# Early gather of the first 16 batches, and a sixth stage for the second dense layer, in a fused attention, expert and graph kernel

**Trace summary.** How to read it: one execution, slowest core, us unless ns; L and a number is a source line. 1 busy time by engine, 2 the same in 40 slices (tenths; PEclk the granted TensorE clock), 3 DMA queues, 4 the chain that set the end, 5 groups by cost and what they waited for, 6 DMA issues and landing times. The chain is left out here.

```text
span 1126.0 us, 25114 instructions
## 1 busy us (share of the span) xinstructions
PE 978.4 (87%) x7932; PEld 821.5 (73%) x7980; DVE 741.5 (66%) x2234; ACT 674.2 (60%) x1670; POOL 478.4 (42%) x474
## 2 busy tenths in 40 slices
PE   1688998998999999999999924899999998559998
PEld 1577887887677789999999922666666665349997
DVE  4678888886551045555545523488898896569998
ACT  4445665655333446666656612688888887467773
POOL 2545664652064554444400046677767722011111
PEclk9879998998899999999999966999999999769999
DMA  7900100011614127777666411111111100001111
GB/s 201 373 3 35 44 37 28 38 40 67 171 63 134 50 89 207 202 210 202 184 174 177 138 47 47 33 34 29 33 31 31 34 5 1 0 1 37 30 38 47
DMA packets 91705, 94.14 MB, mean 84 GB/s; under 512 B 16336, under 2 KB 69712, under 8 KB 90448
## 3 DMA queue, kind: packets, MB, share of 16 engines
q1 hardware_dynamic: 71936, 50.40, 14.3%
q10 hardware_dynamic: 11472, 25.63, 8.3%
q0 software_dynamic: 8192, 16.79, 5.1%
HBM read 52.54 MB, written 33.96 MB: 77 GB/s over the span
## 5 line engine op out<-in xcount | busy, mean ns | idle before, releaser
L1548 POOL DMA_INDIRECT g_y<-slot_rows_out,slots x128 | 129.2, 1010 | 144.5 <-SPq L1977 92.9
L1283 POOL DMA_INDIRECT slot_rows_in<-xn_all,slots x128 | 127.1, 993 | 139.0 <-DMA slot_rows_in<-xn_all,slots 95.5
L1170 ACT ACTIVATE s_hT<-s_hp,expert 128x256 f32<-128x256 f32 x284 | 111.6, 475 | 54.9 <-PE s_hp L1161 54.5
L1183 PE MATMUL s_yp<-w_experts,s_hT 128*128 x1136 | 138.3, 276 | 0.0
L1183 PEld LDWEIGHTS s_yp<-w_experts,s_hT 128*128 128x128 f32 x1136 | 133.2, 193 | 0.0
L1191 DVE TENSOR_TENSOR xnT_all<-s_yp,expert 128x256 f32<-128x256 f32 x71 | 30.1, 425 | 118.0 <-PE s_yp L1183 118.0
L489 DVE SCALAR_TENSOR_TENSOR l_mi<-l_sbc,mT 128x512 bf16<-128x512 f32 x128 | 84.5, 670 | 6.5 <-PE l_sbc L480 5.6
L1159 PE MATMUL s_hp<-e_xh,e_wh 128*128 128x256 f32 x284 | 86.7, 305 | 0.0
L1082 ACT ACTIVATE s_hT<-s_hp,b_shared 128x512 f32<-128x512 f32 x64 | 44.0, 687 | 65.6 <-PE s_hp L1065 64.1
L1161 PE MATMUL s_hp<-e_xh,e_wl 128*128 128x256 f32 x284 | 80.8, 284 | 0.0
L1160 PE MATMUL s_hp<-e_xl,e_wh 128*128 128x256 f32 x284 | 80.7, 284 | 0.0
(11 more groups left out here) (322 smaller groups left out, 2646.3 us busy)
## 6 DMA issues: line engine op xcount, KB each, us to landing
expert<-expert_rows ACTq DMA_DIRECT2D x65, 322.0 KB, 3.3
slot_rows_in<-zeros SPq DMA_DIRECT2D x9, 1024.0 KB, 11.6
xnT_all<-slot_rows_in SPq DMA_DIRECT2D x71, 128.0 KB, 2.9
slot_rows_out<-xnT_all SPq DMA_DIRECT2D x71, 128.0 KB, 2.5
xn_all<-l_xr SPq DMA_DIRECT2D x16, 256.0 KB, 2.3
xnT_all<-l_rT SPq DMA_DIRECT2D x16, 256.0 KB, 2.3
out_dram<-f_ot SPq DMA_DIRECT2D x16, 256.0 KB, 2.3
w_experts<-in_L_ffn_W2p_dram SPq DMA_DIRECT2D x8, 256.0 KB, 3.7
```

What stands on the lines that cost most here:

```text
L1170: nc.scalar.activation(hT[q % 2][:, c, :], hp[:, c, 0:TILE], ACT.Gelu, bias=wt[q][:, F + c:F + c + 1]).then_inc(s["h_ok"], 1)
L1183: ins = pe.matmul(yp[q % 2][:, h * D:(h + 1) * D], hT[q % 2][:, c, h * P:(h + 1) * P], w2, start=(c == 0 and h == 0), stop=(c == FC - 1), ...
L1283: pool.indirect_dma_start(k.rows_in, bass.IndirectOffsetOnAxis(ap=k.slots[:, c, b:b + 1], axis=0), k.xn[:, b, :], None).then_inc(scattered ...
L1548: pool.indirect_dma_start(y_slot[c][:, b, :], None, k.rows_out, bass.IndirectOffsetOnAxis(ap=k.slots[:, c, b:b + 1], axis=0))\
```

**Timings so far.**

- time before, median of 3 runs: 1120.74 us (1118.97 to 1123.56)
- profiled execution: 1127.73 us, its span 1126.0 us
- granted TensorE clock, mean over the span: 0.942
- busy: TensorE, VectorE, ScalarE, GpSimd: 978.4, 741.5, 674.2, 478.4 us
- TensorE busy, 650 to 720 us (before the slots are full): 32.64 us
- TensorE busy, 740 to 760 us: 18.75 us
- granted clock, 660 to 680 us and 740 to 760 us: 0.50 and 1.00
- DMA share, 28 to 56 us, 400 to 500 us, 740 to 760 us: 0.97, 0.65, 0.13

**Reference program.**

```python
# second block: experts
shared = gelu(x @ W1s + b1s) @ W2s + b2s
rw = softmax(x @ Wr); topw, topi = top_k(rw, 2); topw = topw / sum(topw)
h = gelu(einsum('bsd,edf->bsef', x, W1p) + b1p)
priv = einsum('bsef,efd->bsed', h, W2p) + b2p
return shared + einsum('bsed,bse->bsd', priv, mask)      # mask: topw at topi
# third block: graph
def _gat(inp, adj_mask, W, a):
    h = inp @ W
    f1, f2 = h @ a[:F_, 0], h @ a[F_:, 0]
    e = leaky_relu(f1[:, :, None] + f2[:, None, :], 0.2)
    if adj_mask is not None:
        e = where(adj_mask[None] > 0, e, NEG_INF)
    return elu(einsum('bij,bjf->bif', softmax(e, axis=2), h))
out = relu(x @ mlp1_w + mlp1_b)                          # 128 -> 256
residual = out
out = elu(_gat(relu(out), None, W_fc, a_fc)) + residual
out = relu(out @ mlp2_w + mlp2_b)                        # 256 -> 128, "the second dense layer"
residual = out
out = elu(_gat(relu(out), adj, W_hand, a_hand)) + residual
return relu(out)
```

**Modification.**

1. Rows of batches 0 to 15 (groups 0 to 3) are gathered by GpSimd in the expert block, once it has scattered its rows. It waits until `y_ok` says that the last tile that holds a row of the chunk (8 batches) has been stored; that tile is found by new small VectorE instructions and a transpose in the routing part, and read as a register.
2. The gathered rows land in `xn_all` and in free rows of `xnT_all`, which stay allocated through the graph block, in place of the two buffers `g_y`.
3. `rows_out` is zeroed in DRAM during the first block, with nine DMAs of at most 1 MB issued between the stores of its groups.
4. In the graph block the second dense layer with its ReLU becomes a stage of its own (`r`), one slot after the residual: the stages n, a, b, c, r, d, e work on groups g+5, g+4, g+3, g+2, g+1, g and g-1, so there is one slot more. GpSimd gathers groups 4 to 15, from the slots -2 to 8 on.
5. In TensorE's slot `pe_c_dense` stands behind `pe_a_transpose` and ahead of `pe_b_f2`, where it stood behind `pe_a_dense`. In VectorE's slot `dve_e_out` stands ahead of `dve_c_max`; in ScalarE's slot `act_c_r2` stands behind `act_b_sum`.

The diff, cut to its core (what is left out allocates buffers, transposes `last_of`, and moves the counts of some waits by one group, as in `pe_b_h1`):

```diff
--- before.py
+++ after.py
@@ -810,8 +810,13 @@
                 for c in range(k.zero_dmas):
                     sp.dma_start(rows[:, 2048 * c:2048 * c + 2048], k.zeros[:]).then_inc(k.slots_zeroed, 16)
                 sp.wait_ge(k.slots_zeroed, 16 * k.zero_dmas)
+                rows = k.rows_out.rearrange("(p n) d -> p (n d)", p=P)
                 for g in range(GROUPS):
                     sp_keep(sp, g)
+                    if g < k.zero_dmas:
+                        some = rows[:, 2048 * g:min(2048 * g + 2048, rows.shape[1])]
+                        sp.dma_start(some, k.zeros[:, 0:some.shape[1]]).then_inc(k.out_zeroed, 16)
+                sp.wait_ge(k.out_zeroed, 16 * k.zero_dmas)
                 sp.wait_ge(s["xr_kept"], 16 * GROUPS)
                 sp.wait_ge(s["rT_kept"], 16 * GROUPS)
...
@@ -933,6 +939,12 @@
 CHUNKS = BATCHES // CHUNK
 FAR = 1000.0
 USED = 4096.0
+GATHERED_EARLY = 2
+
+
+def slot_rows(k, c, b):
+
+    return k.xn[:, b, :] if c == 0 else k.xnT[:, (b + 2 * AHEAD * TILE // P) % BATCHES, :]
 
 
...
@@ -1286,6 +1306,23 @@
                 for c in range(TOPK):
                     pool.wait_ge(scattered[c], 16 * BATCHES)
                 pool.memset(pool_fence[:, CHUNKS - 1:CHUNKS], 0.0).then_inc(s["arrived"], 1)
+
+                pool.wait_ge(s["table"], 1)
+                for n in range(TOPK * CHUNK * EC):
+                    b, c = n // TOPK, n % TOPK
+                    if n % (TOPK * CHUNK) == 0:
+                        at = b // CHUNK
+                        stored = pool.value_load(last_at[at:at + 1, 0:1], min_val=1 + U, max_val=TILES + U)
+                        pool.wait_ge(s["y_ok"], stored)
+                        pool.tensor_tensor(gather_fence[:, at:at + 1], k.ones[:, 0:1], k.ones[:, 0:1], ALU.mult)
+                    wait(pool, early[c], 16 * b)
+                    if n % IN_A_ROW == 0:
+                        wait(pool, early[1 - c], 16 * b)
+                    pool.indirect_dma_start(
+                        slot_rows(k, c, b), None, k.rows_out,
+                        bass.IndirectOffsetOnAxis(ap=k.slots[:, c, b:b + 1], axis=0)).then_inc(early[c], 16)
+                for c in range(TOPK):
+                    pool.wait_ge(early[c], 16 * CHUNK * EC)
 
             @block.scalar
             def _(act):
...
@@ -1423,6 +1460,12 @@
                 dve.tensor_scalar(payload[:, 0:EXPERTS, 0], em8[here], float(EXPERTS), None, ALU.add)
                 dve.tensor_tensor(payload[:, 0:EXPERTS, 1], tile_at[:], place[:], ALU.subtract)
                 dve.tensor_copy(payload[:, 0:EXPERTS, 2], needs[:])
+                fold(dve.tensor_scalar(after_place[:], place[:], float(1 + U), None, ALU.add))
+                fold(dve.scalar_tensor_tensor(holds[:], counts[here, 128:128 + EC * EXPERTS]
+                                              .rearrange("p (c e) -> p c e", e=EXPERTS), j_start[here],
+                                              after_place[:].unsqueeze(1).to_broadcast([J, EC, EXPERTS]),
+                                              ALU.is_gt, ALU.mult))
+                dve.tensor_reduce(last_of[:], holds[:], AX.X, ALU.max)
                 fold(dve.scalar_tensor_tensor(marked[:], valid[:], -FAR, place[:], ALU.mult, ALU.add))
                 dve.tensor_tensor(is_tile[:, 0:EXPERTS], marked[:].unsqueeze(2).to_broadcast([J, EXPERTS, TILES]),
                                   tile_far[here].unsqueeze(1).to_broadcast([J, EXPERTS, TILES]), ALU.is_equal)\
...
@@ -1437,6 +1480,8 @@
                 fold(dve.tensor_reduce(fold_1[:], fold_p1, AX.X, ALU.add))
                 dve.wait_ge(s["tab_ps"], 1)
                 dve.tensor_copy(k.tile_table[:, 0:TILES], counts[0:3, 184:184 + TILES])
+                fold(dve.tensor_reduce(last_f[:], counts[0:EC, 16:16 + J], AX.X, ALU.max))
+                dve.tensor_copy(last_at[:], last_f[:])
                 dve.wait_ge(k.experts_loaded, 16 * k.expert_dmas)
                 b2 = k.b_experts[:, :, FC:FC + D]
                 dve.tensor_tensor(b2, b2, k.b2_shared[:].unsqueeze(1).to_broadcast([P, EXPERTS, D]), ALU.add)\
...
@@ -1461,6 +1506,9 @@
                 dve_shared_add(dve, GROUPS - 1, 1)
                 dve_xT(dve, 0, 1)
                 tiles(dve_slot, dve)
+                for q in range(U):
+                    dve.wait_ge(out[q], 16 * len(range(q, TILES, U)))
+                dve.memset(store_fence[:], 0.0).then_inc(s["y_ok"], U)
 
 
 H1, FD = 2, 2 * D
...
@@ -1491,7 +1539,7 @@
             return ctx.enter_context(nc.semaphore("g_" + name))
 
         G4 = [P, GB, P]
-        y_slot = [sb(f"y{c}", [P, BATCHES, D]) for c in range(TOPK)]
+        FIRST = GATHERED_EARLY * CHUNK // GB
         st, fence, lnv = sb("st", [P, GB, 6]), sb("fence", [P, 1]), sb("lnv", [P, GB])
         mv = [sb(f"mv{p}", [P, GB, 2]) for p in range(2)]
         st4, mv4, fence4 = sb("st4", [P, GB, 6]), sb("mv4", [P, GB, 2]), sb("fence4", [P, 1])
@@ -1539,23 +1587,24 @@
 
         def pool_gather(pool, g, which):
 
+            later = g - FIRST
             for n in which:
                 b, c = g * GB + n // TOPK, n % TOPK
                 if n < TOPK:
-                    wait(pool, gathered[1 - g % 2][c], 16 * GB * ((g + 1) // 2))
+                    wait(pool, gathered[1 - g % 2][c], 16 * GB * ((later + 1) // 2))
                 else:
-                    wait(pool, gathered[g % 2][c], 16 * (GB * (g // 2) + n // TOPK))
-                pool.indirect_dma_start(y_slot[c][:, b, :], None, k.rows_out,
+                    wait(pool, gathered[g % 2][c], 16 * (GB * (later // 2) + n // TOPK))
+                pool.indirect_dma_start(slot_rows(k, c, b), None, k.rows_out,
                                         bass.IndirectOffsetOnAxis(ap=k.slots[:, c, b:b + 1], axis=0))\
                     .then_inc(gathered[g % 2][c], 16)
 
-        def dve_n_combine(dve, g, half, p, c):
-
-            wait(dve, gathered[p][c], (half + 1) * 16 * GB)
+        def dve_n_combine(dve, g, p, c):
+
+            wait(dve, gathered[p][c], (g // 2 + 1 - FIRST // 2) * 16 * GB)
             if c == 1:
                 wait(dve, s["one_in"], g + 1)
             for b in range(GB):
-                ins = dve.scalar_tensor_tensor(batch(k.x, g, b), batch(y_slot[c], g, b),
+                ins = dve.scalar_tensor_tensor(batch(k.x, g, b), slot_rows(k, c, g * GB + b).unsqueeze(1),
                                                k.weights[:, c, bass.ds(g * GB + b, 1)], batch(k.x, g, b),
                                                ALU.mult, ALU.add)
             ins.then_inc(s["one_in"] if c == 0 else s["comb"], 1)
@@ -1612,7 +1661,7 @@
 
         def pe_b_h1(pe, g, p):
             wait(pe, s["r1_ok"], (g + 1) * H1)
-            wait(pe, s["h2_ok"], g - 1)
+            wait(pe, s["h2_ok"], g - 2)
             for b in range(GB):
                 wait(pe, s["h1_ok"], g * GB + b - 1)
                 for c in range(H1):
...
@@ -1860,32 +1909,32 @@
             dve.tensor_scalar(k.mean_var[:, bass.ds(g * GB, GB), :], mv4[:], 1.0, None, ALU.mult)\
                 .then_inc(s["kept4"], 1)
 
-        def pe_slot(pe, g, half, p, on):
+        def pe_slot(pe, g, p, on):
             q = 1 - p
             if on["d"]:
                 pe_d_h2(pe, g, p)
                 pe_d_f2(pe, g, p)
             if on["c"]:
-                pe_b_sums(pe, g + 1, q)
+                pe_b_sums(pe, g + 2, p)
             if on["b"]:
-                pe_b_h1(pe, g + 2, p)
+                pe_b_h1(pe, g + 3, q)
             if on["a"]:
-                pe_a_transpose(pe, g + 3)
+                pe_a_transpose(pe, g + 4)
+            if on["r"]:
+                pe_c_dense(pe, g + 1)
             if on["b"]:
-                pe_b_f2(pe, g + 2, p)
+                pe_b_f2(pe, g + 3, q)
             if on["d"]:
                 pe_d_transpose(pe, g)
             if on["a"]:
-                pe_a_dense(pe, g + 3)
-            if on["c"]:
-                pe_c_dense(pe, g + 1)
+                pe_a_dense(pe, g + 4)
             if on["d"]:
                 pe_d_sums(pe, g)
                 pe_d_r2(pe, g, p)
             if on["b"]:
-                pe_b_transpose(pe, g + 2)
-
-        def act_slot(act, g, half, p, on):
+                pe_b_transpose(pe, g + 3)
+
+        def act_slot(act, g, p, on):
             q = 1 - p
             if on["d"]:
                 act_d_h2(act, g)
@@ -1894,85 +1943,78 @@
             if on["d"]:
                 act_d_sum(act, g)
             if on["a"]:
-                act_n_rstd(act, g + 3, q)
+                act_n_rstd(act, g + 4, p)
             if on["e"]:
                 act_e_exp2(act, g - 1)
             if on["c"]:
-                act_c_exp(act, g + 1)
+                act_c_exp(act, g + 2)
             if on["b"]:
-                act_b_h1(act, g + 2, p, 0)
+                act_b_h1(act, g + 3, q, 0)
+                act_b_h1(act, g + 3, q, 1)
+            if on["c"]:
+                act_c_exp2(act, g + 2)
             if on["b"]:
```

(97 more changed lines are left out.)

**Estimate beforehand.** The prediction took the graph slots to be bound by the chain from score matmuls through sums, maximum, exponential and division to the transpose. Its terms: 1120.7 - 8 + 25 = 1138 us, range 1117 to 1148.

**Effect.** The kernel now needs 2.6% more time.

The changed kernel takes 1147.44 us, the kernel before 1119.74 us in the same comparison: a ratio of 1.0256, 95% interval 1.0208 to 1.0305. It is slower by 2.6%.

A forecast was written before the change was run, and what follows sets the result against it.

The forecast's parts named there:

- The first transpose about 17 us sooner, through the early gather: Start of the graph block: without waits of 8.99 us for gathered rows and 12.79 us for a division, about 17 us sooner.
- The stage more takes all but 1 us of it: Graph pipeline: one more slot of about 16 us, so the first group enters the second attention only about 1 us sooner.
- The zeroing and the early gathers hide in the earlier stages: Stages ahead of the graph block: zeroing the output rows and gathering early should hide there; no time was added for them.
- Lighter slots at the end, 7 us: End of the graph stage: the last groups' early stages are done a slot before, estimated gain 7 us.
- The sums 2.3 us later in each slot: Full slots: score matmuls behind the dense layer end near 901.4, so ScalarE's sums start 2.3 us later than at 899.15.
- Twelve slots, partly absorbed, 25 us: Graph stage: each full slot grows by about 2.3 us; over some 12 slots, with part absorbed, a cost of 25 us.
- The sum, 1138 us, up to 1148: Whole kernel: 1120.7 - 8 + 25 = 1138 us, range 1117 to 1148; slower given 0.81.
- One cause: TensorE's slot: the second dense layer, about 1.8 us plus its bank wait, ahead of the score matmuls; total cost 25 us.

**Why the prediction had the side and the mechanism, but too small a loss.**

The main cause of the 2.6%: the second dense layer, with its wait for VectorE's read of its bank, now stands ahead of the first attention's score matmuls in TensorE's order. So the sums start 12.8 us into a slot instead of 10.4 us, and so does all that hangs on them: maximum, exponential, division, transpose. Each full slot takes 19.5 us instead of 16.8 us, 32.4 us over twelve slots. With two buffers for the residual and the dense layer left where it was, the slots stayed at 20.0 us (1.0318 of the time before), so this chain holds them by itself.

Moving the dense layer back alone won nothing either: behind the score matmuls, with one residual buffer, the kernel took 1.0284 of the time before (slots of 19.3 us). There a second chain took over, through GpSimd: the dense layer frees the one residual buffer late, and the division stands behind the residual and two gathers in GpSimd's queue. In the changed kernel that chain lay behind the first: GpSimd stood idle for 1.80 us ahead of the division, and for 4.17 us once the gathers had ended, in slots of the same length. With both undone, two buffers and the dense layer behind the score matmuls, the kernel took 0.9970 of the time before (17.5 us).

Point by point:

- *The first transpose about 17 us sooner, through the early gather.* Right: 19.9 us sooner.
- *The stage more takes all but 1 us of it.* Right: the second attention starts 65.6 us after the last expert result instead of 66.8, 1.2 us sooner. With the early gather and no stage more it started after 46.2 us, and the kernel took 0.9880 of the time before. So the gather is a gain and the stage the loss.
- *The zeroing and the early gathers hide in the earlier stages.* Right as far as the traces show: the routed tiles took 241.5 us from first to last result, before 242.7 us. The first block, in which the output rows are zeroed, ended 7.6 us sooner than before, but at a higher granted clock, so that a small cost of the zeroing isn't ruled out.
- *Lighter slots at the end, 7 us.* Too much: 3.3 us. The first of these slots is still as long as the full ones, 19.0 us. In the next two the granted clock was 0.76 and 0.75, and the dense layer, after waits of 3.9 and 5.1 us for VectorE's read of its bank (L1774 at 970.50 and 984.37 us), took 3.78 us instead of 1.98. With the dense layer behind the score matmuls and two residual buffers the waits were the same, but the first slot took 16.9 us and the dense layer of the second 1.99 us, and the end gave 8.0 us.
- *The sums 2.3 us later in each slot.* Right in kind and nearly in size: they start 12.8 us into a slot at full clock instead of 10.4 us.
- *Twelve slots, partly absorbed, 25 us.* This step failed. Nothing was absorbed, though the prediction had just said itself that nothing shortens what follows; twelve times 2.3 us is 28 us. And the longer wait has a price of its own. TensorE waits 2.04 us for the division at the end of each slot, and it began five of the twelve at a lower granted clock. In one of them (0.55 from 865.8 to 869.5 us, so mostly at 1.2 GHz) the second attention's first two groups of matmuls took 1.57 and 1.91 us instead of 1.06 and 1.02 us. These five slots lasted 19.9 to 20.2 us, where the others took 18.8 to 19.3. The term measured 32.4 us.
- *The sum, 1138 us, up to 1148.* With 1.2 and 3.3 us of gain instead of 8, and 32.4 us of cost instead of 25, the loss is 27.9 us instead of 17. The median of 1147.44 us lies just inside the range, but the ratio of 1.0256 on the 1120.74 us that the prediction started from gives 1149.4 us, just above it.
- *One cause.* Right for the loss itself, but the prediction says nothing of the second chain, which the diff left standing close behind: the residual waits for the last dense layer's read (`r2_ps`), harmless while that layer ran in the same slot as its residual. So moving the dense layer alone would have been a wrong repair.

The lower clock fits the Trainium skill, "TensorE: Matmul & The Clock Gate", Part 1, by which a gate sets the clock by how busy TensorE has been recently. The trace agrees: the granted clock was 1.00 in all four stretches of 40 us from 740 to 900 us before, and 0.91 in two of the same four after.

What stays open: with both undone the slots are still 0.8 us longer than before. In a slot at full clock the transpose comes 6.77 us after the sums start (861.67 less 854.90) instead of 6.04 us. Most of that is one VectorE pass on the sums (L1698 at 856.12), which takes 1.54 us beside GpSimd's residual, where it took 0.81 us before. The residual comes later in the slot, since the maximum does (8.8 us into it instead of 7.8): VectorE's new order puts other work ahead of it. That order is the likely reason; undoing it wasn't tried on that kernel.

**What to carry to other kernels.**

Before a piece of work moves to another slot, follow its output buffer and its input buffer round the loop: who may write them again, and what stands behind that in the queue of an engine that works in order. Where undoing one suspect changes nothing, look in its trace for the chain that took over, and undo the pair: a chain that lies close behind the first hides what its repair is worth. And a change of two parts is best timed in its parts, since here one was worth 1.2% (0.4 to 2.0) and the other more than ate it.

**What the runs showed of the hardware.**

A wait can cost more than itself. With VectorE's read of the dense layer's bank put 1.2 us later, the dense layer waited 1.5 us longer, and in the slot read the score matmuls behind it took 3.16 us instead of 1.88 us at the same size, with a granted clock of 0.69 over the two; the slots of that execution grew by 2.5 us.

VectorE slows beside GpSimd. With the dense layer behind and one residual buffer, the final add to x (L1900, 128x512) took 2.12 us while GpSimd's residual ran (852.85 to 855.53 us); in the changed kernel, clear of the residual (861.97 us), it took 0.68 us. The kernel before has the same once, at 966.49 us: 1.90 us beside the residual. Which of the two starts first matters. The VectorE pass on the sums of the first attention took 1.54 us where it began during the residual (with the dense layer behind and two buffers). Where it began 0.2 us ahead of the residual (at 852.62 us, with one buffer), it kept its 0.69 us, and the residual took 2.68 us instead of 2.35. By the Trainium skill, "GPSIMD Engine Reference", section Architecture, GpSimd's read and write port to SBUF is shared with VectorE; the trace agrees in that the add is slow beside the residual, while other VectorE instructions beside it kept their length (the maximum of L1699 at 853.35 took 0.69 us), so not every form pays.
